# Layer 1's Toeplitz tile loaded from ACT's DMA queue in place of SP's

**Trace summary.** The page is one execution under the profiler, slowest core; times in us unless marked ns, Lnnn a source line. Parts: engine busy times, 40 slices in busy tenths (PEclk is TensorE's granted clock), DMA queues, the critical chain, the costliest instruction groups (busy, mean ns, idle before and its releaser), DMA issues.

```text
span 1415.0 us, 47934 instructions
## 1 busy us (share of the span) xinstructions
PE 1360.7 (96%) x12464; PEld 1242.1 (88%) x12464; DVE 1205.4 (85%) x4322; ACT 1170.3 (83%) x3719; POOL 1130.5 (80%) x1925
## 2 busy tenths in 40 slices
PE   5868999999999999999999999999999999999996
PEld 2337999999999999999999999999999999999985
DVE  4316999999999999999999999999999999999983
ACT  2447888888888888888888888888888888888882
POOL 0016888898889888898889888988889888988883
PEclk8989999999999999999999999999999999999998
DMA  9997788888888889889888988988988888888863
GB/s 352 418 348 161 170 182 182 187 180 185 180 195 173 188 183 188 179 187 182 185 186 178 185 181 189 175 189 182 188 178 185 182 186 180 185 177 187 180 139 53
DMA packets 185910, 271.94 MB, mean 192 GB/s; under 512 B 23840, under 2 KB 124064, under 8 KB 181792
## 3 DMA queue, kind: packets, MB, share of 16 engines
q1 hardware_dynamic: 185456, 271.08, 85.9%
q10 hardware_dynamic: 432, 0.59, 0.1%
HBM read 119.99 MB, written 17.37 MB: 97 GB/s over the span
## 4 chain that ended last, share of the span: by engine, by line
PE 87%; DMA 5%; SPq 2%; POOL 2%; DVE 2%; issue 2%; ACT 1%; POOLq 0%; DVEq 0%; ACTq 0%
PE C_bank L211 19%; PE T_bank L439 15%; PE C_bank L216 11%; PE S_bank L415 9%; PE A_bank L454 8%; PE A_bank L427 6%; PE A_bank L466 6%; PE C_bank L232 6%; PE A_bank L232 6%; DMA pair_sb<-in_pairT 3%; SPq L243 2%; POOL PR L960 1%; PE T_bank L370 1%; DMA TP<-filters_dram 1%; DMA STACK<-QKS 1%
## 5 line engine op out<-in xcount | busy, mean ns | idle before, releaser
L960 POOL TENSOR_SCALAR PR<-PR,inv_sum 128x256 f32<-128x256 f32 x1024 | 511.7, 516 | 53.4 <-DVE inv_sum L811 49.8
L622 ACT ACTIVATE PR<-PR,neg_max 128x256 f32<-128x256 f32 x1024 | 511.1, 505 | 16.9 <-DVE neg_max L802 11.6
L802 DVE CUSTOM_DVE_ANT_0 PR<-S_bank,PB 128x256 f32<-128x256 f32 x1024 | 380.7, 417 | 79.8 <-PE S_bank L415 74.4
L439 PE MATMUL T_bank<-ident_sb,PR 128*128 128x128 f32 x2048 | 268.9, 273 | 4.9 <-POOL PR L960 2.1
L211 PE MATMUL C_bank<-TXS,XS 128*128 128x256 f32 x1152 | 262.8, 317 | 8.6 <-ACT XS L660 6.1
L211 PE MATMUL C_bank<-TYS,US 128*128 128x256 f32 x1152 | 255.9, 312 | 3.2 <-ACT U L667 2.9
L439 PEld LDWEIGHTS T_bank<-ident_sb,PR 128*128 128x128 f32 x2048 | 228.2, 140 | 9.5 <-POOL PR L960 6.1
L636 ACT COPY PT<-T_bank 128x512 f32<-128x512 f32 x384 | 213.2, 590 | 23.1 <-PE T_bank L439 23.0
L415 PE MATMUL S_bank<-STACK 128*128 128x256 f32 x1024 | 194.1, 302 | 3.9 <-DMA STACK<-QKS 2.3
L622 ACT ACTIVATION_READ_ACCUMULATOR PR<-PR,neg_max 128x1 f32 x1024 | 197.6, 193 | 0.0
L211 PEld LDWEIGHTS C_bank<-TXS,XS 128*128 128x128 f32 x1152 | 176.7, 191 | 11.2 <-issue 10.1
(11 more groups left out here) (69 smaller groups left out, 2762.0 us busy)
## 6 DMA issues: line engine op xcount, KB each, us to landing
STACK<-QKS SPq DMA_DIRECT2D x1024, 128.0 KB, 2.4
TP<-filters_dram SPq DMA_DIRECT2D x192, 256.0 KB, 5.0
pair_sb<-in_pairT SPq DMA_DIRECT2D x32, 1024.0 KB, 8.8
XT<-in_xT SPq DMA_DIRECT2D x64, 256.0 KB, 5.5
XR<-in_x SPq DMA_DIRECT2D x64, 256.0 KB, 4.7
out<-OUT SPq DMA_DIRECT2D x64, 256.0 KB, 4.9
W<-in_w SPq DMA_DIRECT2D x4, 256.0 KB, 9.8
filters_dram<-taps ACTq DMA_DIRECT2D x3, 192.0 KB, 9.8
```

Of the source, the lines that this page charges most:

```text
L439: last = nc.tensor.transpose(T_bank[h % 2][:, j * L + b * P:j * L + (b + 1) * P], PR[:, h, b, j * P:(j + 1) * P], ident_sb[:, :])
L622: nc.scalar.activation(PR[:, h, b, :], PR[:, h, b, :], ACT.Exp, bias=neg_max[:, h, b:b + 1], scale=-1.0, accum_out=row_sum[:, h, b:b + 1]) ...
L802: nc.vector.tensor_tensor_reduce(out=PR[:, h, b, :], in0=S_bank[h % 2][:, b * L:(b + 1) * L], in1=PB[:, h, b, :], scale=-1.0, scalar=3.0e3 ...
L960: nc.gpsimd.tensor_scalar(PR[:, h, b, :], PR[:, h, b, :], inv_sum[:, h, b:b + 1], 1.0, ALU.mult, ALU.mult).then_inc(norm_done, 1)
```

**Timings so far.**

- median of 3 runs: 1419.81 us (1415.48 to 1424.09)
- profiled execution: 1416.8 us, span 1415.0 us
- TensorE busy: 1360.7 us, 96%
- VectorE busy: 1205.4 us, 85%
- ACT busy: 1170.3 us, 83%
- GpSimd busy: 1130.5 us, 80%
- GpSimd idle ahead of line 935 (`TYS` from `TP`), ended by the tile's DMA: 89.3 us in 60 waits
- tile's DMA, issue to landing: median 5.0 us

**Task.**

```python
# layer 0, for each channel n (8 heads of 32)
q, k, v = x @ Wq + bq, x @ Wk + bk, x @ Wv + bv
scores = einsum('bnihd,bnjhd->bnhij', q, k) / sqrt(32) + pair_bias
x = layernorm(x + softmax(scores) @ v @ Wo + bo) * gamma + beta
# layers 1 to 3, for each channel
hx, hy = implicit_filter(z, X...), implicit_filter(z, Y...)   # sine MLPs with decay
k = einsum('ijk,imk->ijmk', hx, hy)
x = irfft2(rfft2(x, 512) * rfft2(k, 512) / 512)[:256, :256] + x * bias
```

**Change tried.** The load of layer 1's tile leaves SP's program. ACT issues it behind its cast of X for layer 2, which is the cast `x_high(n - 3, 2)`, for channel n - 2, the one whose convolutions come in the next step. The same wait on `c_done` and the same `load_toeplitz` are used. The second, identical definition of `begins` is dropped.

```diff
-        def begins(channel, first):
-
-            return exists(channel) and not (isinstance(channel, int) and channel < first)
-
...
                     next_stack(n - 2, 1)
                 if begins(n - 2, 1):
                     next_stack(n - 2, 2)
-                if begins(n - 4, 1):
-                    next_toeplitz(n - 4, 1)
                 if begins(n - 2, 1):
                     next_stack(n - 2, 3)
...
+            def next_toeplitz(m, layer):
+                act.wait_ge(c_done, 6 * (m - 1) + (2 * layer + 2))
+                load_toeplitz(act, m, layer)
+
             def step(n):
...
                 copy_pt(n - 1, 2)
                 copy_pt(n - 1, 3)
                 x_high(n - 3, 2)
+                if begins(n - 2, 1):
+                    next_toeplitz(n - 2, 1)
                 exps(n - 1, 7)
                 copy_pt(n - 1, 4)
                 copy_pt(n - 1, 5)
```

**Predicted.** The prediction took TensorE, busy for all 200.00 us between 600 and 800 us, to bound the kernel. No change in 60 steps and about 2 us less at the end gave 1418 us, range 1409 to 1429 us.

**Outcome.** Change in run time: +0.67%.

The kernel became slower: 1431.39 us median of 11 runs (1425.59 to 1435.23) against 1419.95 us (1415.31 to 1429.79, 11 runs), an estimated ratio of 1.0067 with a 95% interval of 1.0046 to 1.0088 (the two medians alone give 1.0081). The profiled execution took 1435.03 us, with a span of 1433.2 us.

A forecast was written before the change was run, and what follows sets the result against it.

The forecast's parts named there:

- GpSimd's wait for the tile: Early in a step GpSimd idles 1.36 us for layer 1's tile; this should all but vanish, counted as no gain.
- the size of what was added: One issue in ACT's program between the cast and head 7's exponentials: 0.45 us at most, less what the cast hides.
- 0.5 us of slack between the reciprocal and the transposes: For heads 6 and 7: 0.21 us before GpSimd's normalisation plus 0.30 us before the transposes, estimated to absorb ACT's issue.
- nothing counted behind them: Between 600 and 800 us TensorE does not wait for GpSimd, busy 177 of 200 us, so nothing was counted.
- The rival that was named: ACT's issue takes 0.75 us beside SP's stack issues, passing the slack by 0.25 us in 63 steps: about 1435 us; slower 0.15.
- The 1 to 3 us hoped for at the end: Where the loop runs out and GpSimd's chain shows, 1 to 3 us may come back; about 2 us was counted.

**Why the prediction was wrong.**

- **The main cause.** ACT's issue of the load delays the exponentials of head 7 by 0.20 us per step, and with them GpSimd's program, which then loses its turn against VectorE twice: it starts second and is held up. First, its normalisation of head 7 starts 0.04 us behind VectorE's layer norm instead of 0.15 us ahead; the pair takes 1.33 us for 1.10, and TensorE's weight loads for the transposes wait 0.33 us. Second, its split of the next channel's layer 0 tile starts 0.09 us behind the operation in which VectorE writes the low part of `X` (`XS`), instead of 0.17 us ahead, and takes 0.59 us for 0.41; the low part of the tile, for which TensorE's next convolution waits, is 0.28 us later. Undisturbed steps grow by the same 0.28 us, from 19.95 to 20.23 us. A copy of 96 columns on ACT at that place, with all loads left on SP, did the same: 20.23 us per step and 1439.85 us beside 1424.16 us.
- **Which of the two turns counts.** The second is enough: in six steps of the kernel with the copy the normalisation kept its turn and TensorE waited 0.07 us at the transposes, but the split lost its turn, and five of the six are 20.23 us long. In eight steps of the kernel before the normalisation alone lost its turn, for other reasons; TensorE waited 0.15 us (median) there, and six of the eight are 20.05 or 20.06 us. In the changed kernel both delays reach TensorE within about 0.01 us of each other. What the first would cost there without the second was not tried.
- **How it adds up.** Over the last 61 of the 63 steps between starts of the values' product, the mean step went from 20.06 to 20.26 us in the two profiles; 0.20 us x 61 is 12 us, against 11.4 us between the medians. The two profiled spans are 18.2 us apart, of which 3.5 us lie ahead of the first values' product and 2.6 us behind the last. The mean grew by less than the undisturbed step because the profile of before holds more longer steps; in eleven of them, too, GpSimd loses one of the two turns. Why it does so there was not tried.
- **Right: GpSimd's wait for the tile is worth nothing.** With the tile loaded early on SP that wait fell from 89.3 to 0.3 us and the kernel took 1419.87 us beside 1424.16 us, a ratio whose interval, 0.9957 to 1.0011, holds 1. The Trainium skill, in "DMA: Bandwidth & Descriptors", section "Issuing engines are not separate DMA queues", says that issuing from several engines saves only the sequencer's time to start the transfer. The trace agrees: the tile takes 4.9 us from issue to landing on ACT's queue and took 5.0 us on SP's.
- **Right: the size of what was added.** The prediction put the issue at 0.45 us at most, in part hidden behind the cast; 0.45 us was the median of three issues, the longest of which took 0.51 us. It takes 0.40 us and runs beside the cast, and the exponentials come 0.20 us later.
- **Wrong: 0.5 us of slack between the reciprocal and the transposes, and nothing counted behind them.** This is the step that failed, in four places. The 0.21 us between the reciprocal's end and GpSimd's start was counted as slack; GpSimd had finished its earlier work 0.06 us before, and the gap is 0.21 us (median), and never under 0.20 us, in all six profiles: it is read here as the time that the signal takes. The 0.30 us ahead of the transposes was counted to the matmul; the operand that GpSimd writes goes in by a weight load, and the first one of head 7 came 3.83 us behind the values' product, only 0.12 us behind GpSimd's end at 3.72, of which 0.05 us passes between GpSimd's end and a load that waits for it. So 0.07 us was free there, for a delay of 0.19 us. The pair was taken to keep its 1.10 us wherever it starts. And GpSimd's later work was counted for nothing because TensorE was busy for all of 200 us and showed no wait for GpSimd; but TensorE's next convolution already waited about 0.04 us per step for GpSimd's low part of the tile, so TensorE was not alone in bounding the step.
- **The missing term is contention between VectorE and GpSimd.** With VectorE's layer-norm operation cut to 16 columns in the changed kernel, GpSimd's pair took 0.94 us, its split 0.41 us, and the steps 19.91 us, though ACT's 0.20 us stayed. Of the delay of 0.42 us at the end of the pair 0.23 us is this term and 0.19 us is ACT's; the next operation of GpSimd, 0.73 us for 0.90, pays most of the 0.23 us back before the second turn is lost. The Trainium skill, in "SBUF — State Buffer", section "Who interferes with whom", states the rule: a VectorE instruction with two SBUF inputs contends with a GpSimd instruction that reads SBUF, and "Issue order, not op shape, decides who blocks." The trace agrees: VectorE's operation reads `Y` and `brow_sb`, and as the order turned round VectorE's two operations went from 1.22 to 1.03 us and GpSimd's two from 1.10 to 1.33 us.
- **The rival that was named had the right place and the wrong size of the issue and of the slack.** It asked for an issue of 0.75 us, slowed by SP's stack transfers, to pass the slack. The issue measured 0.385 to 0.415 us in all 63 cases; a smaller delay was enough because the slack was smaller. That its 0.25 us per step and its 1435 us lie near the measured 0.28 us and 1431.39 us is luck: the issue was not slow, and contention made up the difference. Moved behind ACT's copies of heads 4 and 5, the same issue on the same queue cost nothing that the medians show: 1425.8 us beside 1424.16 us, a ratio of 1.0020 (0.9995 to 1.0045).
- **The 1 to 3 us hoped for at the end did not show.** From the last values' product to the end of the span the kernel takes 64.3 us and took 61.7 us. The mean granted clock of that stretch was 0.80 after and 0.89 before, so this says nothing on the load.

**What to carry to other kernels.**

Moving an issue off a busy queue onto a compute engine takes time of that engine at that place; here 0.20 us was enough to lengthen every step by 0.28 us. Choose a place where the engine waits for something anyway, and check what the next instructions feed. When counting slack along a chain of engines, take off the time that each signal needs, count to the weight load rather than to the matmul, and look at which instructions of VectorE and GpSimd lie side by side: here a shift of 0.2 us turned their order round in two places. Follow the delayed engine to every place where the bounding engine next needs it: an engine that is busy throughout can still be waiting a few hundredths of a microsecond per step. Steps of one trace in which things happened to fall otherwise are a free experiment.

**What had not been expected of the hardware.**

- A DMA issue on ACT that takes 0.40 us runs beside the cast in front of it and delays the instruction behind it by 0.20 us. Behind two copies, ahead of a wait, it delayed nothing (ACT's next cast still waited 0.52 us for TensorE).
- VectorE's `scalar_tensor_tensor` and GpSimd's `tensor_scalar`, both 128x256 in f32, hold each other up by turns: GpSimd's first operation takes 0.48 us when it starts 0.15 us ahead and 0.72 us when it starts 0.04 us behind. So do VectorE's `tensor_tensor` for `XS` and GpSimd's `tensor_scalar` for `TYS`: the latter takes 0.41 us when it starts 0.17 us ahead and 0.59 us when it starts 0.09 us behind, and with the issue moved behind ACT's copies the former took up to 2.90 us, its median being 0.52 us, while GpSimd worked without a pause.
